# Layer norm's last groups shared with ScalarE and a second bank, first keys in another bank, matrix maximum first in the attention block

## The chip, the cores and the metric

The kernel runs on all 8 cores of one Trainium2 chip. Each pair of cores has one of four images; the two cores of a pair compute the same first block and then each its half of the tokens of the last stage (even or odd ones). The metric is the device time of the slowest core in microseconds, the median of several executions. The cores don't exchange data.

## The reference

Two layers on x of shape (4, 128, 64, 64). The first is an involution: a 7x7 kernel of dilation 2 for each pixel and each of 8 channel groups, made from the pixel itself. The second is an attention over windows of 64 tokens followed by a long causal convolution with 16 spectral filters. Cut to what matters here:

```python
x = x + involution(group_norm(x))               # 7x7, dilation 2, 8 groups
t = to_tokens(x)                                # (4, 4096, 128)
t = t + attention(ln_t(t), w_qkv, w_proj, b_proj)
t = t + stu(ln_t(t), sigma, phi, M_u, M_phi_plus, M_phi_minus, log_weights, gumbel)

def ln_t(v):                                    # the layer norm of both blocks below
    return (v - mean(v, -1)) / sqrt(var(v, -1) + 1e-5)

def attention(x):                               # windows of 64 tokens, 4 heads of 32
    q, k, v = split(x @ w_qkv.T)
    a = softmax(where(causal, q @ k.T * 32**-0.5, -10000.0))
    return (a @ v) @ w_proj.T + b_proj
```

## The kernel before, in words

Every engine has its own instruction stream, written out by hand, and semaphores between them; what stands in one stream runs in that order. The kernel has three stages, in blocks that end with a barrier of all engines: the setup, the involution with the first layer norm, and the attention with everything behind it.

**The end of the involution block.** The layer norm works on 8 groups `c` of 512 tokens, in rounds `r` (`norm(r)` in each stream). For a group, TensorE transposes four tiles of X from channels-first to tokens-first (`to_rows`, line 673) into one of three places of `psR`; VectorE takes statistics (`count`, line 943, and `find`, line 951); ScalarE takes the root (`take_root`, line 765); VectorE inverts it (line 956) and normalises four tiles of 128x128 out of PSUM into `rows` (line 961); TensorE transposes them back (`to_columns`, line 682) into `psB`, one bank of 512 columns; and ScalarE evacuates that into XN (`columns_out`, line 769). The places `rows`, `rstd` and `mv` have two slots, so group c waits for group c - 2. `psX` is the bank pair into which the involution's windows are transposed before, and it is idle in the last rounds.

**The start of the attention block.** It works on 8 chunks `c` of 512 tokens in steps `s` from -1 on: step s makes queries, keys and values of chunk s + 1, scores of chunk s, softmax of chunk s - 1, and turns (transposes) and weighs chunk s - 2. The PSUM tile `psZT` has four banks: `psQ` takes queries and then keys of the same chunk, `psT` (two banks) the turned probabilities, `psG` the values and projections. For one chunk the chain is: queries (line 1356) and keys (line 1362) on TensorE, each evacuated by ScalarE (lines 1701, 1717); values (line 1373); scores (line 1391), evacuated at line 1693; the causal mask by GpSimd (line 1322); on VectorE the row maximum and its subtraction (`shift`, lines 1873 and 1875); the exponential on ScalarE (line 1706); sum, reciprocal and product on VectorE (`normalise`, lines 1880 to 1884); `turn` on TensorE (line 1407).

Two scales are worked out beside it: one of the filters (`filters_weighed`, `largest_tap`, `filters_scaled`, lines 1918 to 1931) and one of the mixing matrices (`largest_matrix`, line 1910, over 4096 values a partition; `largest_of_matrices`, line 1971; `scale_of_matrices`, lines 1975 to 1977). Each needs a transpose and a broadcast by TensorE in between (lines 1486 and 1490 for the filters, 1510 and 1514 for the matrices), which use the banks of `psT`. The first turn waits for both scales, since it overwrites those banks.

Behind the attention come the second layer norm (its normalisation by ScalarE, line 1780), the spectra, and the long loop of filter products and mixdown (lines 1615 and 1633).

## Time and profile before

| | |
|---|---|
| median of 3 runs | 518.15 us (516.83 to 518.55) |
| profiled execution | 523.29 us, span of its slowest core (core 1) 521.7 us |
| spans of the 8 cores in it | 506.7 to 521.7 us |
| TensorE busy, core 1 | 422.4 us (81%) |
| VectorE, ScalarE, GpSimd busy | 345.6, 280.6, 147.0 us |
| end of the involution block, start of the attention block, core 1 | 175.4 us, 175.7 us |

A span runs from a core's first instruction to its last. All stretches below are in microseconds from the span's start, on core 1 unless a group says otherwise. PE is TensorE, DVE VectorE, ACT ScalarE, POOL GpSimd. A product of fp32 operands is shown as two passes, so one 128x512 product is a row with x2.

### The profile page before, as it was taken

To read this page: it belongs to the slowest core of one execution; us is meant where nothing else is said; L and a number is where in the kernel's file an instruction comes from. 1 tells how busy PE (TensorE), PEld (TensorE's weight loads), DVE (VectorE), ACT (ScalarE), POOL (GpSimd) and SP (SyncE) were. 2 spreads that over 40 slices of the span, in tenths; PEclk is the share of its full clock that TensorE was granted. 3 is DMA by queue.
4 is the path that set the end of the run, shared out by engine and by line. 5 is a ranking of instruction groups with operands and counts; after the bars stand their busy time and mean duration, and the time that the engine had idled before them with its cause. 6 is when DMAs were issued, how large, how long until landed. Compare 5 with 4: busy or idle time off the path is not lost.

```text
span 521.7 us, 15556 instructions; the slowest of 8 cores (506.7 to 521.7 us)
## 1 busy us (share of the span) xinstructions
PE 422.4 (81%) x6127; PEld 323.6 (62%) x6127; DVE 345.6 (66%) x577; ACT 280.6 (54%) x438; POOL 147.0 (28%) x151
## 2 busy tenths in 40 slices
PE   0235886978785598898748998799999999999997
PEld 0124674757574255455535433388888888888876
DVE  4688384867578378748784884867777777777602
ACT  0343572848643356556445982656666666666512
POOL 7389058685420055111200794000000000000000
PEclk9995798999888599989987999689999999999999
DMA  5400042333200001959995455989979899980002
GB/s 146 111 22 1 3 131 77 111 98 89 80 3 2 22 1 32 285 175 271 279 168 121 163 198 155 154 160 170 175 167 171 166 165 171 181 178 10 1 0 82
DMA packets 50338, 61.25 MB, mean 117 GB/s; under 512 B 6650, under 2 KB 45148, under 8 KB 47964
## 3 DMA queue, kind: packets, MB, share of 16 engines
q1 hardware_dynamic: 50268, 60.27, 50.6%
q8 instruction: 50, 0.82, 0.7%
q14 instruction: 20, 0.16, 0.1%
HBM read 40.33 MB, written 19.92 MB: 115 GB/s over the span
## 4 chain that ended last, share of the span: by engine, by line
PE 47%; DVE 8%; issue 5%; ACT 4%; DMA 1%; SPq 1%; POOL 0%; DVEq 0%; ACTq 0%; POOLq 0%
PE psZT L1633 24%; PE psS L1615 5%; PE psZT L1615 3%; PE psZT L1654 2%; PE psS L1497 2%; PE psZT L1356 1%; PE psZT L1438 1%; DVE shared L2097 1%; DVE red L1873 1%; PE psS L1391 1%; PE psZT L1407 1%; PE psS L1555 1%; PE psZT L1373 1%; DVE red L1880 1%; DVE f_m L1947 1%
## 5 line engine op out<-in xcount | busy, mean ns | idle before, releaser
L1633 PE MATMUL psZT<-shared,M 128*128 128x256 f16 x1152 | 141.7, 274 | 0.6 <-DVE shared L2097 0.6
L1633 PEld LDWEIGHTS psZT<-shared,M 128*128 128x128 f16 x1152 | 112.8, 98 | 15.7 <-issue 1.3
L2097 DVE SCALAR_TENSOR_TENSOR shared<-psS,scales,shared 128x1024 f16<-128x1024 f32 x64 | 81.3, 1281 | 32.2 <-ACT shared L1837 32.2
L1837 ACT ACTIVATE shared<-psS,scales 128x1024 f16<-128x1024 f32 x64 | 70.8, 1115 | 47.9 <-PE psS L1615 34.4
L2097 DVE SCALAR_TENSOR_TENSOR shared<-psZT,scales,shared 128x1024 f16<-128x1024 f32 x32 | 41.0, 1282 | 15.4 <-ACT shared L1837 15.3
L744 ACT ACTIVATE win<-psX 100x512 f32<-100x512 f32 x64 | 35.0, 593 | 23.5 <-PE psX L641 23.5
L1837 ACT ACTIVATE shared<-psZT,scales 128x1024 f16<-128x1024 f32 x32 | 35.7, 1115 | 22.0 <-PE psZT L1615 16.2
L1322 POOL TENSOR_SCALAR_AFFINE_SELECT shared<-shared 64x1024 f32<-64x1024 f32 x16 | 18.8, 1177 | 86.6 <-ACT shared L1693 85.9
L641 PE MATMUL psX<-weights,strip 128*100 128x128 f32 x256 | 39.2, 300 | 4.8 <-issue 2.5
L1615 PE MATMUL psS<-filt_room,U 96*128 96x256 f16 x256 | 39.9, 280 | 2.7 <-DMA U<-ufreq 2.2
L904 DVE COPY wide<-psW 100x1024 f32<-100x1024 f32 (+1 forms) x32 | 33.9, 1087 | 8.8 <-PE psW L625 7.3
L641 PEld LDWEIGHTS psX<-weights,strip 128*100 128x100 f32 x256 | 30.8, 141 | 7.7 <-issue 6.2
L625 PE MATMUL psW<-red,taps 98*128 98x64 f16 x512 | 22.5, 205 | 13.7 <-DVE wide L904 7.0
L553 POOL TENSOR_TENSOR M<-M 128x512 f32<-128x512 f32 x16 | 23.0, 1437 | 37.9 <-ACT M L756 37.9
L659 PE MATMUL psM<-wide,win 100*32 100x32 f32 x2048 | 26.5, 203 | 7.0 <-issue 4.5
L659 PEld LDWEIGHTS psM<-wide,win 100*32 100x32 f32 x2048 | 22.4, 115 | 14.4 <-issue 14.3
L1615 PEld LDWEIGHTS psS<-filt_room,U 96*128 96x128 f16 x256 | 25.2, 99 | 8.5 <-issue 4.9
L625 PEld LDWEIGHTS psW<-red,taps 98*128 98x128 f16 x512 | 19.5, 105 | 15.7 <-issue 15.0
L1615 PE MATMUL psZT<-filt_room,U 96*128 96x256 f16 x128 | 20.1, 280 | 2.2 <-DVE shared L2097 2.2
L1391 PEld LDWEIGHTS psS<-shared 32*64 32x64 f32 x512 | 8.0, 140 | 19.2 <-issue 19.0
L608 PE MATMUL psW<-strip,wrT 128*96 128x256 f32 x32 | 12.1, 538 | 8.3 <-POOL strip L543 8.3
L915 DVE SCALAR_TENSOR_TENSOR X<-psM,span_m,X 128x256 f32<-128x256 f32 x32 | 15.4, 481 | 5.1 <-PE psM L659 3.3
(242 smaller groups left out, 734.8 us busy)
## 6 DMA issues: line engine op xcount, KB each, us to landing
filt<-filt_room SPq DMA_DIRECT2D x16, 768.0 KB, 8.5
filt_room<-filt SPq DMA_DIRECT2D x48, 256.0 KB, 5.8
raw<-m_raw SPq DMA_DIRECT2D x16, 512.0 KB, 4.2
filt_room<-filt SPq DMA_DIRECT2D x48, 128.0 KB, 5.1
ufreq<-shared SPq DMA_DIRECT2D x48, 128.0 KB, 2.1
U<-ufreq SPq DMA_DIRECT2D x48, 128.0 KB, 3.1
U<-ufreq SPq DMA_DIRECT2D x48, 64.0 KB, 3.5
X<-x SPq DMA_DIRECT2D x4, 512.0 KB, 7.7
```

The lines of the kernel that those rows point to most:

```text
L553: nc.gpsimd.tensor_tensor(half_m[:, n % 2], part[:, 0:2], part[:, 2:4], ALU.add).then_inc(paired, 1)
L625: last = nc.tensor.matmul(psW[:, (cl + 1 + g) % 2, at * BLKS:(at + 1) * BLKS], taps_all[:, tap:tap + P], red[:, cl % 2, at * BLKS:(at + 1) ...
L641: last = nc.tensor.transpose(psX[0:WINP, nb * P:(nb + 1) * P], flat[:, nb, 40 * r:40 * r + WINP], ident[:])
L659: last = nc.tensor.matmul(bank[32 * ct:32 * ct + 32, :, r % 2 * 4:r % 2 * 4 + 4, nb * 4:nb * 4 + 4], win[:, r % 2, nb, 32 * ct:32 * ct + 3 ...
L744: nc.scalar.activation(win[:, r % 2, 4 * half:4 * half + 4].rearrange("p n c -> p (n c)"), psX[0:WINP, half * CH:(half + 1) * CH], ACT.Cop ...
L904: nc.vector.tensor_copy(band[:, cl % 2, :, g, 0:mine], src[:, :, 0:mine]).then_inc(w_out, 1)
L915: nc.vector.scalar_tensor_tensor(out=xv, in0=psM[:, q % 2, g * 256:(g + 1) * 256].rearrange("p (m x) -> p m x", m=8), scalar=span_m[:, 4 + ...
L1322: nc.gpsimd.affine_select(out=rows, in_=rows, compare_op=ALU.is_ge, fill=NEG, base=0, pattern=[[0, NPAIR * HEADS], [-1, WIN]], channel_mul ...
L1615: last = nc.tensor.matmul(slots_c[n % SLOTS_C][:, wl * COLS:(wl + 1) * COLS], U[0:ROWS_UF, s, w, q * P:(q + 1) * P], moving, start=True, s ...
L1633: last = nc.tensor.matmul(psZ[:, s, 0:2 * XS], M[:, mh, q, k * P:(k + 1) * P], Y[:, s, yh, q, 2 * k:2 * k + 2].rearrange("p r x -> p (r x) ...
L1837: nc.scalar.activation(dst, src, ACT.Copy, scale=scales[:, 0:1]).then_inc(y_hi, 1)
L2097: nc.vector.scalar_tensor_tensor(out=low, in0=src, scalar=scales[:, 0:1], in1=high, op0=ALU.mult, op1=ALU.subtract).then_inc(y_lo, 1)
```

## The change

It does three things. (1) Groups 5 and 7 of the first layer norm are normalised by ScalarE, as scale times value plus offset, where VectorE works out the offset (one product on 128x4); their tiles are transposed back into `psX` in place of `psB`, and evacuated from there. (2) The keys of chunk 0 go into the first bank of `psT`; so they don't wait for the evacuation of the queries. (3) VectorE's reduction over the matrices is the first thing in the attention block, the two transposes of the largest values stand behind step 0, and both broadcasts and both scales are made within step 1, on VectorE between shift and normalisation of chunk 0.

```diff
@@ -448,7 +448,18 @@
             psX = ps("psX1", [P, 2 * CH], st1)
 
             psR = psW[:].rearrange("p s (h i c) -> p (s h) i c", h=2, i=TILES)[:, 0:3]
-            psB = psW[:, 1, CH:2 * CH]
+
+            BY_SCALAR = (5, 7)
+            normed_s, offset_s = sem("ln_normed_s"), sem("ln_offset_s")
+
+            def normed_by(c):
+                if c in BY_SCALAR:
+                    return normed_s, BY_SCALAR.index(c) + 1
+                return normed, sum(n not in BY_SCALAR for n in range(c + 1))
+
+
+            def columns_bank(c):
+                return psX[:, 0:CH] if c in BY_SCALAR else psW[:, 1, CH:2 * CH]
             LAST_UNIT = 3
 
 
@@ -667,7 +678,7 @@
                     def to_rows(c):
                         pe.wait_ge(o_out, 2 + 4 * LAST_UNIT + c // 2 + 1)
                         if c >= 3:
-                            pe.wait_ge(normed, c - 2)
+                            pe.wait_ge(*normed_by(c - 3))
                         for i in range(TILES):
                             lo = c * CH + i * P
                             last = nc.tensor.transpose(psR[:, c % 3, i], X[:, 0, lo:lo + P], ident[:])
@@ -675,11 +686,13 @@
 
 
                     def to_columns(c):
-                        pe.wait_ge(normed, c + 1)
-                        if c:
-                            pe.wait_ge(back, c)
+                        pe.wait_ge(*normed_by(c))
+                        if c == BY_SCALAR[0]:
+                            pe.wait_ge(t_out, 16 * UNITS)
+                        elif c:
+                            pe.wait_ge(back, c - 1 if c > BY_SCALAR[0] else c)
                         for i in range(TILES):
-                            last = nc.tensor.transpose(psB[:, i * P:(i + 1) * P], rows[:, c % 2, i], ident[:])
+                            last = nc.tensor.transpose(columns_bank(c)[:, i * P:(i + 1) * P], rows[:, c % 2, i], ident[:])
                         last.then_inc(back_mm, 1)
 
                     def norm(r):
@@ -766,13 +779,23 @@
 
                     def columns_out(c):
                         act.wait_ge(back_mm, c + 1)
-                        nc.scalar.activation(XN[:, 0, 2 + c * CH:2 + (c + 1) * CH], psB, ACT.Copy).then_inc(back, 1)
+                        nc.scalar.activation(XN[:, 0, 2 + c * CH:2 + (c + 1) * CH], columns_bank(c), ACT.Copy).then_inc(back, 1)
+
+                    def normalise(c):
+                        act.wait_ge(offset_s, BY_SCALAR.index(c) + 1)
+                        act.wait_ge(back_mm, c - 1)
+                        for i in range(TILES):
+                            last = nc.scalar.activation(rows[:, c % 2, i], psR[:, c % 3, i], ACT.Identity,
+                                                        scale=rstd[:, c % 2, i:i + 1], bias=offset[:, c % 2, i:i + 1])
+                        last.then_inc(normed_s, 1)
 
                     def norm(r):
                         if 0 <= r - 3 < NCH:
                             take_root(r - 3)
                         if 0 <= r - 5 < NCH:
                             columns_out(r - 5)
+                        if r - 3 in BY_SCALAR:
+                            normalise(r - 3)
 
                     def unit(b, cl, another):
                         for r in range(8):
@@ -953,8 +976,14 @@
 
                     def normalise(c):
                         dve.wait_ge(rooted, c + 1)
+                        if c == BY_SCALAR[1]:
+                            dve.wait_ge(normed_s, 1)
                         nc.vector.reciprocal(rstd[:, c % 2], root[:, c % 2]).then_inc(inverted, 1)
                         dve.wait_ge(inverted, c + 1)
+                        if c in BY_SCALAR:
+                            nc.vector.scalar_tensor_tensor(out=offset[:, c % 2], in0=mv[:, c % 2, :, 0], scalar=-1.0, in1=rstd[:, c % 2],
+                                                           op0=ALU.mult, op1=ALU.mult).then_inc(offset_s, 1)
+                            return
                         if c >= 2:
                             dve.wait_ge(back_mm, c - 1)
                         for i in range(TILES):
@@ -1057,6 +1086,10 @@
             psS = ps("psS", [P, HEADS, CH], st2)
             psZT = ps("psZT", [P, 4, CH], st2)
             psQ, psT, psG = psZT[:, 0], psZT[:, 1:3], psZT[:, 3]
+
+
+            def keys_bank(c):
+                return psQ if c else psT[:, 0]
 
             filt_zero = sem("filt_zero")
             wave_T = sem("wave_T")
@@ -1358,8 +1391,9 @@
 
                     def keys(st):
                         c, s, b, n = st.chunk(1)
-                        pe.wait_ge(q_out, c + 1)
-                        nc.tensor.matmul(psQ[:], wqkvT[:, 1], XN[:, b, 2 + n * CH:2 + (n + 1) * CH], start=True,
+                        if c:
+                            pe.wait_ge(q_out, c + 1)
+                        nc.tensor.matmul(keys_bank(c), wqkvT[:, 1], XN[:, b, 2 + n * CH:2 + (n + 1) * CH], start=True,
                                          stop=True).then_inc(k_mm, 1)
 
                     def values(st):
@@ -1454,6 +1488,9 @@
                             scores(st, (3,))
                         if st.has(-2):
                             turn(st, (1,))
+                        if st.s == 1:
+                            filter_scale()
+                            matrix_scale()
                         if st.has(1):
                             keys(st)
                             values(st)
@@ -1556,13 +1593,9 @@
 
                     for i in range(-1, ALL):
                         step(Step(i))
-                        if i == -1:
+                        if i == 0:
                             largest_filter()
-                        if i == 0:
-                            filter_scale()
                             largest_matrix()
-                        if i == 1:
-                            matrix_scale()
 
 
                     last_but_one, last_one = Step(ALL), Step(ALL + 1)
@@ -1714,7 +1747,7 @@
                     def keys_out(st):
                         c, s, _, _ = st.chunk(1)
                         act.wait_ge(k_mm, c + 1)
-                        nc.scalar.activation(ks[:, s % 2], psQ[:], ACT.Copy).then_inc(k_out, 1)
+                        nc.scalar.activation(ks[:, s % 2], keys_bank(c), ACT.Copy).then_inc(k_out, 1)
 
                     def values_out(st):
                         c, s, _, _ = st.chunk(1)
@@ -1894,6 +1927,9 @@
                     def step(st):
                         if st.has(-1):
                             shift(st)
+                        if st.s == 1:
+                            filters_scaled()
+                            scale_of_matrices()
                         if st.has(-3):
                             add_projection(st)
                         if st.has(-1):
@@ -2038,14 +2074,11 @@
                         step(Step(i))
                         if i == -1:
                             chain(nc.vector.memset(h_n[:, 0:2], 0.0))
+                            largest_matrix()
                             filters_weighed()
+                        if i == 0:
                             largest_tap()
-                            largest_matrix()
-                            filters_scaled()
-                        if i == 0:
                             largest_of_matrices()
-                        if i == 1:
-                            scale_of_matrices()
                         if i in FILTERS_AT:
                             for n in FILTERS_AT[i]:
                                 filter_low(n)
```

On TensorE, the start of the attention block. Before (`wqkvT` and `ident` are parts of `weights`):

```order
L1356 MATMUL psZT<-XN,weights 128x512
L1362 MATMUL psZT<-XN,weights 128x512 [waits q_out]
L1373 MATMUL psZT<-weights,XN 64x64 x16
L1486 MATMUL psZT<-weights,phi_m 1x128 [waits phi_rowmax]
L1391 MATMUL psS<-shared 64x64 [waits k_out]
```

And of the change, to the keys of chunk 2:

```order
L1389 MATMUL psZT<-XN,weights 128x512
L1396 MATMUL psZT<-XN,weights 128x512
L1407 MATMUL psZT<-weights,XN 64x64 x16
L1425 MATMUL psS<-shared 64x64 [waits k_out]
...
L1407 MATMUL psZT<-weights,XN 64x64 x15
L1523 MATMUL psZT<-weights,phi_m 1x128 [waits phi_rowmax]
L1547 MATMUL psZT<-weights,rng 1x128 [waits m_rowmax]
...
L1425 MATMUL psS<-shared 64x64 x24
L1527 MATMUL psZT<-phi_m,weights 128x1 [waits phi_max]
L1551 MATMUL psZT<-rng,weights 128x1 [waits m_max]
L1396 MATMUL psZT<-XN,weights 128x512 [waits q_out]
```

The keys' product lost its wait, the filters' transpose went from ahead of scores 0 to behind values 1, and the two broadcasts stand ahead of keys 2.

On VectorE, from the start of the attention block to the normalisation of chunk 0. Before:

```order
L1924 TENSOR_REDUCE phi_m<-psZT 1x1 [waits phi_maxT]
L1910 TENSOR_REDUCE rng<-matrices 128x1
L1928 TENSOR_SCALAR phi_m<-psZT 128x1 [waits phi_bc]
...
L1971 TENSOR_REDUCE rng<-psZT 1x1 [waits m_maxT]
L1873 TENSOR_REDUCE red1<-shared 128x16 [waits masked]
L1875 TENSOR_TENSOR shared<-shared,red1 128x1024 [waits maxed]
L1880 TENSOR_REDUCE red1<-shared 128x16 [waits exped]
```

And of the change:

```order
L1946 TENSOR_REDUCE rng<-matrices 128x1 [waits scale_step]
L1954 TENSOR_TENSOR shared<-shared,sig_in 128x512 [waits phi_ld]
L1955 TENSOR_REDUCE phi_m<-shared 128x1 [waits scale_step]
L1960 TENSOR_REDUCE phi_m<-psZT 1x1 [waits phi_maxT]
L2007 TENSOR_REDUCE rng<-psZT 1x1 [waits m_maxT]
L1906 TENSOR_REDUCE red1<-shared 128x16 [waits masked]
L1908 TENSOR_TENSOR shared<-shared,red1 128x1024 [waits maxed]
L1964 TENSOR_SCALAR phi_m<-psZT 128x1 [waits phi_bc]
...
L2013 TENSOR_SCALAR scales<-rng 128x1 [waits scale_step]
L1913 TENSOR_REDUCE red1<-shared 128x16 [waits m_scaled,exped]
```

The long reduction went to the front, and seven small instructions went between shift and normalisation of chunk 0.

On ScalarE, the last rounds of the layer norm, of the change (before, roots at line 765 and evacuations at line 769 alternate, and the last three rows are evacuations):

```order
L778 ACTIVATE root<-mv,eps_col 128x4 [waits ln_found,ln_inverted]
L782 ACTIVATE XN<-psX1 128x512 [waits ln_back_mm]
L788 ACTIVATE wide<-psW1,offset,rstd 128x128 [waits ln_offset_s,ln_back_mm]
L788 ACTIVATE wide<-psW1,offset,rstd 128x128 x3
L782 ACTIVATE XN<-psW1 128x512 [waits ln_back_mm]
L782 ACTIVATE XN<-psX1 128x512 [waits ln_back_mm]
```

The four normalising instructions of group 7 stand ahead of the evacuation of group 6.

## Rows read from the trace of the kernel before

**Rows 1.** Windows: stretch, length, busy us of each engine, clock, DMA share, GB/s

```profile
340.00:504.00 164.00, 163.76 (x1488) 145.19 (x1487) 109.94 (x88) 97.80 (x97) 0.00 (x0) 0.99 0.76 135
```

**Rows 2.** Timeline, layer norm's end: start us, us, engine, line, operation, [idle before <-releaser]

```profile
167.84 0.89 DVE L943 BATCH_NORM_STATS2 bn_ln<-psW 128x6 f32<-128x128 f32 x4 [0.44 <-PE psW L673]
...
170.78 0.30 ACT L765 ACTIVATE root<-mv,eps_col 128x4 f32<-128x4 f32 x1 [2.45 <-DVE mv L951]
...
171.18 0.18 DVE L956 RECIPROCAL rstd<-root 128x4 f32<-128x4 f32 x1 [0.55 <-ACT root L765]
...
171.89 1.37 DVE L961 TENSOR_SCALAR wide<-psW,mv,rstd 128x128 f32<-128x128 f32 x4 [0.53 <-DVE rstd L956]
...
173.64 1.09 PE L682 MATMUL psW<-weights,wide 128*128 128x128 f32 x4 [0.84 <-ACT XN L769]
```

**Rows 3.** Timeline, start of the attention block

```profile
175.73 2.04 PE L1356 MATMUL psZT<-XN,weights 128*128 128x512 f32 x2 [1.00 <-PEq L513]
...
177.85 1.28 ACT L1701 ACT_TABLE_LOAD   x1 [2.43 <-PE psZT L1356]
...
179.89 2.04 PE L1362 MATMUL psZT<-XN,weights 128*128 128x512 f32 x2 [2.12 <-ACT shared L1701]
...
181.86 1.98 PE L1373 MATMUL psZT<-weights,XN 128*64 128x64 f32 x32
...
183.77 0.37 PE L1486 MATMUL psZT<-weights,phi_m 128*1 128x128 f32 x1
...
184.07 0.52 PE L1391 MATMUL psS<-shared 32*64 32x64 f32 x16
...
184.51 1.46 PE L1356 MATMUL psZT<-XN,weights 128*128 128x512 f32 x2
```

**Rows 4.** Timeline, from the matrices' reduction to the first turn

```profile
184.45 4.40 DVE L1910 TENSOR_REDUCE rng<-matrices 128x1 f32<-128x4096 f32 x1
...
188.00 2.37 POOL L1322 TENSOR_SCALAR_AFFINE_SELECT shared<-shared 64x1024 f32<-64x1024 f32 x2 [38.91 <-ACT shared L1693]
...
189.41 0.16 DVE L1928 TENSOR_SCALAR phi_m<-psZT 128x1 f32<-128x1 f32 x1 [0.56 <-PE psZT L1490]
...
190.60 0.27 DVE L1971 TENSOR_REDUCE rng<-psZT 1x1 f32<-1x128 f32 x1
...
190.80 1.20 DVE L1873 TENSOR_REDUCE red<-shared 128x16 f32<-128x1024 f32 x1
...
193.96 2.35 POOL L1322 TENSOR_SCALAR_AFFINE_SELECT shared<-shared 64x1024 f32<-64x1024 f32 x2 [0.25 <-POOL filt_room L1333]
...
194.58 1.22 DVE L1880 TENSOR_REDUCE red<-shared 128x16 f32<-128x1024 f32 x1 [1.25 <-ACT shared L1706]
...
197.40 0.15 DVE L1975 TENSOR_SCALAR rng<-psZT 128x1 f32<-128x1 f32 x1
...
198.25 1.22 DVE L1873 TENSOR_REDUCE red<-shared 128x16 f32<-128x1024 f32 x1 [0.17 <-DVE scales L1977]
198.33 0.63 PE L1407 MATMUL psZT<-weights,shared 128*128 128x128 f32 x4 [1.26 <-DVE scales L1977]
```

**Rows 5.** Timeline, queries of steps 4 and 5, core 1 (first two) and core 2

```profile
219.85 2.08 PE L1356 MATMUL psZT<-XN,weights 128*128 128x512 f32 x2
...
233.79 1.12 PE L1356 MATMUL psZT<-XN,weights 128*128 128x512 f32 x2
...
219.88 1.12 PE L1356 MATMUL psZT<-XN,weights 128*128 128x512 f32 x2
...
231.02 1.12 PE L1356 MATMUL psZT<-XN,weights 128*128 128x512 f32 x2
```

**Rows 6.** ScalarE in the second layer norm: groups by line, then timeline

```profile
L1770 ACT ACT_TABLE_LOAD x1 | 1.3, 1283 | 0.4 <-DVE mv L2000 0.4
...
274.66 1.50 ACT L1780 ACTIVATE shared<-psS,offset,rstd 128x128 f32<-128x128 f32 x4
...
276.74 0.16 DVE L2011 SCALAR_TENSOR_TENSOR offset<-mv,rstd 128x4 f32<-128x4 f32 x1
```

## The prediction

> **What bounds the kernel now.** I read the views in this order: the chain that ended last, the timeline of the slowest core around the edits, and the granted clock.
>
> From 340 to 504 us the mixing loop sets the pace: TensorE is busy for 163.76 of 164 us [rows 1]. The diff doesn't touch it, so a gain has to come from in front of it, as an earlier start. The two edited places lie there, one behind the other, and the chain of work passes through both.
>
> Place one is the end of the first block's layer norm, up to 175.7 us on core 1. Three engines hand groups of 512 tokens on, and none is busy throughout. The reader is to see three things there [rows 2]: the statistics of group 7 wait for TensorE at 167.84; the root of group 7 starts at 170.78; and the last transposes, at 173.64, start 0.84 us after TensorE came free, because the evacuation of group 6 has to empty their one bank first.
>
> Place two is the start of the attention block [rows 3]. Queries 0 take TensorE from 175.73 at the low clock. ScalarE then loads a table (1.28 us) before it can evacuate them, and keys 0, which want the same bank, start at 179.89, having waited 2.12 us. Scores 0 start at 184.07. From there the chain is mask (GpSimd, 188.00), shift (VectorE, 190.80), exponential, normalisation (194.58) and turn 0 (TensorE, 198.33) [rows 4]. At both ends of that chain stand small instructions of VectorE for the two scales.
>
> **Keys in a bank of their own: -2.40 us.** Keys 0 no longer wait for the queries' evacuation: the 2.12 us go. From the start of keys 0 to the start of scores 0 before is 184.07 - 179.89 = 4.18 us. Of this 0.30 us (183.77 to 184.07) is the transpose of the filters' largest values, which now stands behind step 0. So scores 0 start at 177.80 + 4.18 - 0.30 = 181.7, against 184.07: 2.4 us earlier. What could step in is the evacuation of keys 0 on ScalarE. The table load ends at 179.13 and the queries' evacuation near 179.8, when keys 0 now start; one more of its kind makes 180.5, before 181.7, so the cover is 1.2 us. Only chunk 0 uses the other bank.
>
> **The matrices' reduction first, scales in the shift's shadow: -0.35 us net.** The 4.40 us reduction at 184.45 [rows 4] now starts as the block does, near 175.9, and ends near 180.4. VectorE has nothing else there but the filters' weighing, and both TensorE transposes that need these two results now come after step 0. It costs nothing, and with 2.4 us of advance it would cost something if it stayed: it ends at 188.85, and shift 0 would like to start at 188.0. Four filter-scale instructions and a 0.27 us reduction stood in front of shift 0 before. The mask ends at 188.00 + 2.37 = 190.37 and the shift starts at 190.80, 0.43 us later, of which about 0.08 us is the hand-over. That gives -0.35 us. In the new place, behind shift 0, the filter scale costs 190.60 - 189.41 = 1.19 us and the matrix scale 198.25 - 197.40 = 0.85 us, 2.04 us together with starts. The gap there, while ScalarE does the exponential, is 1.25 us. So normalisation 0 is late by 0.8 us; but the matrix scale's 0.85 us, which stood between normalisation 0 and both turn 0 and shift 1, is gone. The two cancel. On TensorE two products of 1 column move ahead of keys 2, some 0.4 to 0.6 us; keys 2 are evacuated after the exponential on ScalarE anyhow, with about 1 us to spare.
>
> The mask of chunk 1 could be late next: GpSimd does mask 0, a memset and mask 1, which ends at 193.96 + 2.35 = 196.31 [rows 4], 1.9 us ahead of shift 1; it moves by 2.4 us and shift 1 by 2.7, so it remains hidden.
>
> **The clock: -0.2 us, between 0 and -1.3.** Core 1 stays at the low level through queries 1, which take 1.46 us [rows 3]; the same pair at 2.4 GHz takes 1.12 us [rows 5]. The level rises in the course of them, after TensorE has gone without a gap since 179.89. In the new order it runs without one from 175.73, so the rise should come nearer the block's start. If it does so for scores and queries 1 alone, that is worth 1.46 - 1.12 = 0.34 us and up to 0.15 us in the scores. If it also reaches values 0 (1.98 us at the low level [rows 3]) it is worth up to half of that, 0.8 us more. I take 0.2 us, since cores where the level had already risen there gain nothing from the first part.
>
> **ScalarE's share and two banks in the layer norm: 0, between -0.3 and +0.3 us.** For groups 5 and 7 VectorE's four instructions (1.37 us) become one small product (0.16 us), and ScalarE gets four; the nearest row, its normalisation in the second block, has 1.50 us for four [rows 6]. For group 5 nothing comes of it: VectorE waits 0.44 us for the rows of group 7 at 167.84, and TensorE sends them no sooner, since in front of them stands the transposition of group 4, which waits for a ScalarE evacuation that the edit leaves alone. So the root of group 7 remains at 170.78. Behind it: reciprocal at 171.18 for 0.18 us; the product at once or 0.53 us later, as the instruction behind that reciprocal starts now [rows 2], for 0.16 us [rows 6]; some 0.2 us of hand-over; 1.50 us on ScalarE; 0.15 us to TensorE. The last transposes start between 173.4 and 173.9, against 173.64. The bank's wait (0.84 us) is thus gone and a longer normalisation stands in its place. The transposes of group 6 come 1 us sooner, but their evacuation is queued behind ScalarE's new four instructions; it doesn't release the last ones any more. I take 0. The identity function needs no table of its own here: the second block's normalisation alternates roots and identities, and there is one load in front of all of it [rows 6].
>
> On that normalisation the Trainium skill (ScalarE: Activation LUTs, What ACT_TABLE_LOAD costs) says that every per-partition pointer operand adds about 93 ns to an activation of 186 ns plus 0.833 ns an element, and that neighbours overlap by 93 ns. By that the four would take an estimated 1.64 us and the end of this place would be 0.14 us later; the row has 1.50 us, so the trace is a little shorter.
>
> **Sum.** 0 - 2.4 - 0.35 - 0.2 = -2.95 us, say -2.9, with bounds of -2.4 and -4.3 from the terms. Behind turn 0 all of the attention block follows from the same chain, its stores and loads too, so I expect it to shift as one piece. The profiled execution took 523.29 us (span 521.7 and 1.6 around it); it would become 520.4. The median of the runs shown is 518.15, 5.1 us less than that execution, so the forecast is 515.2 us, 0.56% faster. A difference under about 0.3%, 1.6 us, can't be told from no change for this kernel.
>
> **Rivals.**
> First, the gain is given back by the clock (0.13). The level falls in waits, and not at the same place on all cores: the queries of step 4 start at 219.85 on core 1 and at 219.88 on core 2, at the low level on the one (2.08 us) and the high on the other (1.12 us), and the next step's queries follow at 233.79 and 231.02 [rows 5]. A fall there costs 233.79 - 231.02 = 2.8 us. The time is that of the slowest core; if the new phases give it one fall more, the result is 515.2 + 2.8 = 518.0, no change. Against it: the waits that the edit touches get shorter, none longer.
> Second, the same mechanism decides for slower (0.05): two falls more on the slowest core, at step 4 and at turn 0 or behind the block, 515.2 + 5.6 = 520.8. It takes more than 2.9 + 1.6 = 4.5 us of added low-level time before it shows as slower.
> Third, the shift gets lost in the attention block (0.05): the stores of the filters, whose rate a queue could set rather than the chain, would keep the end of that block where it is. It would leave the 0.3 us of nothing else, 517.8. Against it: each store waits for an evacuation which shifts too.
> Fourth, the clock rises earlier on all cores and falls less in the first turn (0.07): 2.4 + 0.35 + 1.3 + one fall avoided, 2.8, gives up to 6.8; the middle of it 513.
> The Trainium skill (TensorE: Matmul & The Clock Gate, What's actually happening) has the clock throttled by default and released by sustained activity; by that the gapless start speaks for the fourth, and rows 5 show its reverse side, a fall behind a wait.
>
> **How the numbers follow.** The forecast as summed holds 0.70: 513.9 to 515.7 by its bounds, and 513.2 to 516.5 with half the spread of the three runs shown, 0.8 us, on either side. With the fourth, faster has 0.77. No change: 0.13 + 0.05 = 0.18. Slower: 0.05. The range reaches down to half of the fourth and up to the first and third: 513.2 to 517.8.
>
> **What would show it.** In the changed kernel's profile, keys 0 directly behind queries 0 with no wait; scores 0 about 6.0 us after queries 0 begin, not 8.34; the 4.40 us reduction at the block's start; VectorE's seven scale instructions between shift 0 and normalisation 0, the latter no longer waiting for ScalarE; turn 0 about 19.8 us after queries 0, not 22.6; and between the start of group 7's root and queries 0 about 5 us, as now (175.73 - 170.78). It would be wrong if keys 0 waited for something else, if normalisation 0 came 2 us late, or if the time from turn 0 to the end of the attention block grew by more than 1 us.

## The result, and the profile after

The changed kernel takes 516.09 us (median of 20 executions, 513.47 at the lowest), the kernel before 519.82 us beside it on the same chip (median of 20, 516.22 at the lowest). The ratio is 0.9933, with a 95% interval from 0.9905 to 0.996: 0.67% faster, about 3.5 us, by 0.4 to 0.95%. The forecast was 515.2 us and 0.56%. Some executions of any kernel here run with cores of one half of the chip at a lower granted clock and take longer; the ratios leave them out, and e9, e10 and e11, which ran so nearly every time while the kernel before beside them never did, have no ratio.

**The page of the changed kernel.** Busy time of the engines on the slowest core, then the spans of the cores.

```profile
PE 422.3 (81%) x6127; PEld 324.8 (62%) x6127; DVE 345.5 (66%) x571; ACT 283.5 (55%) x446; POOL 146.8 (28%) x151
```

```profile
core 1: 508.1 us, clock 0.943
...
core 5: 520.1 us, clock 0.921
```

ScalarE has eight more instructions (446) and VectorE six fewer (571), the normalisation of two groups. The slowest core's span fell from 521.7 to 520.1 us only; as the cores of one execution lie between 508.1 and 520.1 us, I compare stretches below as means over the eight cores. Both profiled executions (523.29 us before, 521.68 after) were 3.5 to 6 us longer than the medians. The mixing loop is what it was:

```profile
340.00:502.00 162.00, 161.77 (x1480) 143.86 (x1478) 108.50 (x86) 97.82 (x97) 0.00 (x0) 1.00 0.76 136
```

This is the changed kernel's slowest core in a window that answers to [rows 1]: TensorE busy for 161.77 of 162 us. The gain came from in front of it, as it had to.

**The layer norm's end** in the changed kernel, core 1, timeline, to be held against [rows 2].

```profile
165.38 0.89 DVE L966 BATCH_NORM_STATS2 bn_ln<-psW 128x6 f32<-128x128 f32 x4 [0.73 <-PE psW L684]
...
168.36 0.30 ACT L778 ACTIVATE root<-mv,eps_col 128x4 f32<-128x4 f32 x1 [1.77 <-DVE mv L974]
...
168.83 0.18 DVE L981 RECIPROCAL rstd<-root 128x4 f32<-128x4 f32 x1 [0.62 <-ACT root L778]
...
169.12 0.16 DVE L984 SCALAR_TENSOR_TENSOR offset<-mv,rstd 128x4 f32<-128x4 f32 x1
169.44 1.51 ACT L788 ACTIVATE wide<-psW,offset,rstd 128x128 f32<-128x128 f32 x4 [0.29 <-DVE offset L984]
...
171.25 1.09 PE L695 MATMUL psX<-weights,wide 128*128 128x128 f32 x4 [1.98 <-ACT wide L788]
```

From the root to the last transposes it took 173.64 - 170.78 = 2.86 us before and 171.25 - 168.36 = 2.89 us now. The wait for the bank (0.84 us) is gone, and TensorE waits 1.98 us for ScalarE instead: 1.51 us for four instructions where VectorE took 1.37.

**The start of the attention block** in the changed kernel, core 1, timeline, against [rows 3, 4].

```profile
173.33 2.05 PE L1389 MATMUL psZT<-XN,weights 128*128 128x512 f32 x2 [1.00 <-PEq L524]
...
173.99 4.42 DVE L1946 TENSOR_REDUCE rng<-matrices 128x1 f32<-128x4096 f32 x1
...
175.17 1.91 PE L1396 MATMUL psZT<-XN,weights 128*128 128x512 f32 x2
175.46 1.28 ACT L1734 ACT_TABLE_LOAD   x1 [2.43 <-PE psZT L1389]
...
178.92 0.44 PE L1425 MATMUL psS<-shared 32*64 32x64 f32 x16
179.29 1.13 PE L1389 MATMUL psZT<-XN,weights 128*128 128x512 f32 x2
...
182.45 2.37 POOL L1355 TENSOR_SCALAR_AFFINE_SELECT shared<-shared 64x1024 f32<-64x1024 f32 x2 [33.32 <-ACT shared L1726]
...
184.91 1.22 DVE L1906 TENSOR_REDUCE red<-shared 128x16 f32<-128x1024 f32 x1 [0.69 <-POOL shared L1355]
...
189.41 1.22 DVE L1913 TENSOR_REDUCE red<-shared 128x16 f32<-128x1024 f32 x1 [0.17 <-DVE scales L2013]
...
192.46 0.63 PE L1441 MATMUL psZT<-weights,shared 128*128 128x128 f32 x4 [1.26 <-DVE shared L1917]
```

Keys 0 (175.17) have no wait; the table load runs beside them. The long reduction (4.42 us) stands at the block's start. Queries 1, at 179.29, take 1.13 us, the high level, where they took 1.46. The shift (184.91) follows the mask's end (184.82) by 0.09 us, not 0.43. Normalisation 0 (189.41) now waits for VectorE's own scales, not for the exponential. Turn 0 starts 192.46 - 173.33 = 19.13 us after queries 0; it was 22.60.

**Means over the eight cores**, one profiled execution each, us. The first column runs from the end of the last X addition on VectorE to the start of the root of group 7, the second from that root to queries 0; all others run from the start of queries 0 to the start of what they name.

| kernel | last addition to root 7 | root 7 to queries 0 | scores 0 | shift 0 | normalisation 0 | turn 0 | queries 7 | first convolution of the second block |
|---|---|---|---|---|---|---|---|---|
| before | 8.44 | 4.94 | 8.33 | 14.81 | 18.58 | 22.34 | 68.16 | 141.94 |
| after | 8.21 | 4.98 | 5.48 | 11.46 | 15.96 | 19.01 | 66.56 | 140.66 |

The gain at turn 0 is 3.33 us. At queries 7, some 46 us later, 1.60 us of it is left, and 1.28 us at the second block's first convolution. So the shift didn't pass through the block as one piece, and the experiments had two questions: which edit brings what, and what eats half of it. Between turn 0 and queries 7, 0.6 us goes between the queries of step 3 and those of step 4 (queries 5), and 1.0 us between these and queries 6, a stretch that grew from 12.08 to 13.08 us.

**Where it goes.** The changed kernel, core 4, step 4: TensorE's timeline, then three windows.

```profile
211.63 0.34 PE L1425 MATMUL psS<-shared 32*64 32x64 f32 x6 [0.85 <-DVE filt_room L1976]
213.72 0.50 PE L1425 MATMUL psS<-shared 32*64 32x64 f32 x10 [1.74 <-issue]
214.15 2.08 PE L1389 MATMUL psZT<-XN,weights 128*128 128x512 f32 x2
```

```profile
208.00:212.00 4.00, 3.12 (x79) 2.21 (x77) 3.45 (x7) 3.39 (x8) 0.19 (x1) 1.00 0.87 266
212.00:213.70 1.70, 0.00 (x0) 0.00 (x0) 1.70 (x3) 0.26 (x1) 0.00 (x0) 0.85 0.85 257
213.70:216.00 2.30, 2.29 (x12) 0.81 (x12) 1.44 (x2) 0.00 (x0) 0.00 (x0) 0.50 1.02 315
```

In the middle of 16 like products TensorE stops for 1.74 us, and the releaser is "issue": it waits for no semaphore that the trace shows, while the DMA engines are 85% busy. In the third window the granted clock is 0.50, so the level fell in that pause, and the queries take 2.08 us in place of 1.12. The same core before:

```profile
213.35 0.33 PE L1391 MATMUL psS<-shared 32*64 32x64 f32 x5 [0.86 <-DVE filt_room L1940]
214.61 0.43 PE L1391 MATMUL psS<-shared 32*64 32x64 f32 x11 [0.92 <-issue]
```

The pause was there already, with 0.92 us. The mean over the cores is 0.70 us before and 1.29 us after, and it ends between 39.7 and 44.9 us behind queries 0.

The DMA view shows a transfer beside each pause. The profile has a queue q8 for instructions, with 50 packets and 0.82 MB in all. One of them falls into the stretch 211.0 to 211.5 us on core 4 of the changed kernel:

```profile
q8 instruction: 1, 0.02, 11.1%
```

It starts at 211.21 us and takes 0.89, and TensorE goes on at 213.72, 1.62 us behind its end. On all 16 cores of the two kernels the pause ends 1.30 to 1.62 us behind the end of such a packet. All this happens while the queue of the filters' stores is full:

```profile
200.41 44.92 SPq L1310 DMA_DIRECT2D filt<-filt_room  x16
...
254.33 0.32 SPq L1179 DMA_DIRECT2D filt_room<-filt  x1
```

That is SP's queue on core 4 after the change: 16 stores from 200.41 to 245.33 us.

### The profile page after: what moved, and what is told of

Its sections match the earlier page's. It is cut to its first block, busy times and chain, and to the rows that moved or that the text cites. A ratio compares the mean times of both kernels' runs of the same rounds, so it can differ in the third digit from the quotient of the medians.

```text
span 520.1 us, 15560 instructions; the slowest of 8 cores (508.1 to 520.1 us)
## 1 busy us (share of the span) xinstructions
PE 422.3 (81%) x6127; PEld 324.8 (62%) x6127; DVE 345.5 (66%) x571; ACT 283.5 (55%) x446; POOL 146.8 (28%) x151
## 4 chain that ended last, share of the span: by engine, by line
PE 47%; DVE 7%; issue 5%; ACT 4%; DMA 1%; SPq 1%; POOL 0%; DVEq 0%; ACTq 0%; POOLq 0%
PE psZT L1666 24%; PE psS L1648 5%; PE psZT L1648 3%; PE psS L1534 2%; PE psZT L1687 2%; PE psZT L1441 2%; PE psZT L1472 1%; PE psZT L1389 1%; PE psZT L1407 1%; PE psS L1425 1%; DVE shared L2130 1%; ACT shared L1829 1%; PE psZT L1396 1%; ACT shared L1813 1%; DVE red L1906 1%
## 5 line engine op out<-in xcount | busy, mean ns | idle before, releaser
L652 PE MATMUL psX<-weights,strip 128*100 128x128 f32 x256 | 39.7, 304 | 4.0 <-ACT win L757 2.3
L619 PE MATMUL psW<-strip,wrT 128*96 128x256 f32 x32 | 13.2, 581 | 7.4 <-POOL strip L554 7.4
```

Source lines behind the costliest of these rows:

```text
L652: last = nc.tensor.transpose(psX[0:WINP, nb * P:(nb + 1) * P], flat[:, nb, 40 * r:40 * r + WINP], ident[:])
```

## The experiments

All times are against the kernel before, run beside them on the same chip (medians of it from 518.95 to 519.82 us). e5, e11 and e12 contain products whose result nothing reads; beyond that no kernel here leaves out or changes a part of the computation. The edits are shown in parts, as differences from the changed kernel, save for e7 (from e6), e8 (from the kernel before) and the combinations (from e7).

### One edit alone, or one left out

**Keys in a bank of their own, alone.** Two theories of what would then hold shift 0: the matrices' reduction, as the prediction's aside has it, or nothing.

```diff
-            BY_SCALAR = (5, 7)
+            BY_SCALAR = ()
...
+                        if i == -1:
+                            largest_filter()
                         if i == 0:
-                            largest_filter()
+                            filter_scale()
                             largest_matrix()
+                        if i == 1:
+                            matrix_scale()
```

> The kernel before with only the first keys in a bank of their own. From queries 0 to scores 0 (8.3 us on the cores of before, 5.0 to 5.6 in the changed kernel) all theories expect 5.0 to 5.6 us. From queries 0 to turn 0 (22.0 to 22.6 before, 18.5 to 19.2 changed) they differ. Theory A, the prediction's: the 4.40 us reduction stays where it was in time and now holds shift 0 back, so turn 0 comes 20.2 us or later after queries 0. Theory B: the reduction is itself released by TensorE's transpose behind values 0, which moves with the keys, so it moves too and turn 0 comes 19.3 to 19.5 us after queries 0, nearly all of the gain. Time against before: A ratio 0.996, B ratio 0.994.

Measured: 517.46 us, ratio 0.9962 (0.9931 to 0.9993). Scores 0 5.44 us after queries 0 (8.33), shift 0 11.69, turn 0 19.23. Core 2 of this kernel, timeline from scores 0 to shift 0:

```profile
180.63 0.37 PE L1425 MATMUL psS<-shared 32*64 32x64 f32 x16
...
180.81 0.28 DVE L1958 TENSOR_REDUCE phi_m<-psZT 1x1 f32<-1x128 f32 x1 [1.37 <-PE psZT L1520]
181.01 4.40 DVE L1944 TENSOR_REDUCE rng<-matrices 128x1 f32<-128x4096 f32 x1
...
184.08 2.37 POOL L1355 TENSOR_SCALAR_AFFINE_SELECT shared<-shared 64x1024 f32<-64x1024 f32 x2 [33.72 <-ACT shared L1727]
...
186.88 1.20 DVE L1907 TENSOR_REDUCE red<-shared 128x16 f32<-128x1024 f32 x1
```

The long reduction is not at a fixed time. In VectorE's order it stands behind a 0.28 us reduction that waits for TensorE's transpose, and TensorE runs that transpose behind values 0. It thus moves forward with the keys (181.01, 0.38 us behind scores 0, as 184.45 was behind 184.07 before [rows 3, 4]) and still ends before the mask does. The aside in the prediction was wrong: turn 0 comes at 19.23 us, not at 20.2 or later. This edit alone brings 3.1 us at turn 0. The ratio can't decide between the two theories (0.996 and 0.994); its interval holds both.

**The order of the matrices' reduction and the scales, alone.**

```diff
-            BY_SCALAR = (5, 7)
+            BY_SCALAR = ()
...
-                return psQ if c else psT[:, 0]
+                return psQ
```

> The kernel before with only the matrices' reduction first and the scales between shift 0 and normalisation 0. The prediction's term is 0.35 us: turn 0 at 21.9 to 22.2 us after queries 0 on the eight cores, against 22.0 to 22.6. Rival: the part is worth nothing without the earlier keys, 22.3 in the mean. Time the same within 0.3%.

Measured: 517.17 us, ratio 0.9963 (0.9928 to 0.9997). Scores 0 at 8.03 us (8.33): the transpose of the filters' values out of the way, 0.30 us. Shift 0 14.23 (14.81), normalisation 0 18.73 (18.58), turn 0 21.78 (22.34). So 0.56 us at turn 0, of which 0.30 us is the transpose that the prediction had booked under the keys, and 0.26 us the rest. The ratio is lower than the 0.3% expected at most, although queries 7 come no earlier (68.30 us, 68.16 before); what brings it is open.

**ScalarE's share and the two banks, alone.**

```diff
+                        if i == -1:
+                            largest_filter()
...
-                return psQ if c else psT[:, 0]
+                return psQ
```

> The kernel before with only the layer norm's edit (groups 5 and 7 on ScalarE, second bank). The prediction's term is 0: from the root of group 7 to queries 0 4.9 to 5.0 us as before, the root itself no earlier against the last involution products, queries 0 to turn 0 22.3 us as before. Rival: the edit also brings group 7's root forward, by up to 1 us. Time the same within 0.3%.

Measured: 519.07 us, ratio 0.9989 (0.9957 to 1.0021), no difference. Root 7 to queries 0 takes 4.95 us (4.94). The root of group 7 itself stands 7.92 us behind the last addition on three cores and 8.78 on five; before, it was 8.22 on four cores and 8.77 on three, with one between. The smaller value stands on the cores whose granted clock fell latest. Turn 0 comes at 22.67 us (22.34 before).

**All but the normalisation.**

```diff
-            BY_SCALAR = (5, 7)
+            BY_SCALAR = ()
```

> The changed kernel with the layer norm's edit undone. If that edit is worth nothing, the time is that of the changed kernel, ratio to before 0.993 (0.990 to 0.996), turn 0 18.5 to 19.2 us after queries 0. Rival: the edit is worth 1 us or more in either sense, which its ratio against that of the changed kernel and the stretch up to queries 0 would show.

Measured: 515.39 us, ratio 0.9912 (0.9871 to 0.9952), against 0.9933 (0.9905 to 0.996) for the full change: the two can't be told apart. Turn 0 at 18.93 us. Against e1, which differs by the order of the reduction alone, shift 0 is 0.32 us and turn 0 0.30 us earlier. From queries 0 on, e3 is the kernel before and e4 the changed one, so they are a second pair. It shows 3.74 us at turn 0, 1.98 us at queries 7 (68.16 and 66.18) and 2.98 us at the first convolution (142.68 and 139.70). So the loss up to queries 7 is there in both pairs, and how much of the advance is left at the convolution, 1.28 or 2.98 us, one execution of each can't say: the eight cores of the changed kernel alone lie between 136.75 and 145.68 us there.

### What eats the gain

**More products, so that the clock's level holds.** 14 products into an unused part of `psT` where TensorE waits in step 2, and 8 at the start of step 4.

```diff
+                    def fill(n):
+                        for _ in range(n):
+                            nc.tensor.transpose(psT[:, 1, 3 * P:4 * P], ident[:], ident[:])
...
+                        if st.s == 2:
+                            pe.wait_ge(phi_scaled, 1)
+                            fill(6)
+                        if st.s == 4:
+                            fill(8)
...
+                        if st.s == 2:
+                            fill(8)
```

> The changed kernel with 22 products of the identity on TensorE that nobody reads, in its waits ahead of scores 2 (6), turn 0 (8) and scores 4 (8). Theory: of the 3.3 us that turn 0 comes earlier after queries 0, half is lost again by queries 7 because the level falls in just these waits (turn 0 at the low level on 4 cores of 8, the queries of step 4 on 5 or 6). With the waits filled the falls go: turn 0 lasts 0.6 us and the queries of step 4 1.1 us on at least 6 cores, queries 0 to queries 7 takes 64 to 65 us (66.6 in the mean of the changed kernel), and the time is about 1.5 us below the changed kernel's, ratio to before 0.990. Rival: the falls aren't due to these waits, or the loss lies elsewhere; then queries 7 stay at 66 to 67 us and the time at ratio 0.993 or, with the products in the way, above.

Measured: 516.17 us, ratio 0.9936 (0.9904 to 0.9969): as without them. Queries 7 come at 65.82 us, between the theory's 64 to 65 and the rival's 66 to 67; the ratio is the rival's. The first convolution comes 1.8 us earlier (138.84), and the time doesn't show it. Core 1, TensorE's timeline at turn 0 and in step 4:

```profile
193.87 1.09 PE L1476 MATMUL psZT<-weights 128*128 128x128 f32 x8
195.00 0.63 PE L1441 MATMUL psZT<-weights,shared 128*128 128x128 f32 x4
...
215.84 0.43 PE L1458 MATMUL psZT<-shared 64*32 64x64 f32 x7 [2.50 <-issue]
```

The level holds at turn 0 on all eight cores (on four in the changed kernel it is low there). But TensorE's pause for its own instructions grew to 2.5 us in all (1.29), and most of what the clock gave went there. Two cores still run all of step 4's queries at the low level.

**The filters' stores held back.** If the pause comes from the DMA engines being full of stores, it should go when the stores wait.

```diff
                         sp.wait_ge(filt_zero, 3)
+                        sp.wait_ge(s_out, 5)
```

> The changed kernel with SyncE's stores of the filters held back until scores 4 are evacuated. In the changed kernel TensorE waits for nothing but its own instructions ahead of step 4, 0.6 to 1.7 us on the eight cores (mean 1.29; before 0.70), while the DMA engines are over 90% busy with these stores. Theory: the instructions' load queues behind the stores; with the stores later the wait is 0.4 us or less on at least 6 cores, the queries of step 4 are at the low level on fewer cores than 5, and queries 7 come 65.5 us or sooner after queries 0 (66.6). Price: the stores end some 10 us later, and the loads of the filters behind them. If the theory is right and these loads aren't waited for, ratio to before 0.991; if they are, 0.995 or above. Rival: the instruction wait is the same without the stores, and the ratio 0.993.

Measured: median 537.51 us, 518.44 in the profiled execution; the kernel before 518.95 beside it. I read only traces here. Core 4, TensorE in step 4:

```profile
209.27 0.37 PE L1426 MATMUL psS<-shared 32*64 32x64 f32 x16 [0.86 <-DVE filt_room L1977]
209.57 1.12 PE L1390 MATMUL psZT<-XN,weights 128*128 128x512 f32 x2
```

The 16 products run in one piece, the queries at the high level. On all eight cores there is no instruction pause of 0.3 us or more (mean 0.00, was 1.29) and none has low-level queries in step 4 (five had). The instruction packet that started 37.3 to 39.5 us behind queries 0 in the changed kernel starts at 33.2 to 34.7 us here, with the DMA engines all but idle (share 0.00 to 0.03), and TensorE isn't yet through with what it has. Queries 7 come at 62.44 us, 4.1 us earlier than in the changed kernel: more than the whole gain at turn 0. But core 1 shows where that ends, first in SP's queue and then on ScalarE:

```profile
217.72 38.60 SPq L1311 DMA_DIRECT2D filt<-filt_room  x16
...
267.45 0.32 SPq L1179 DMA_DIRECT2D filt_room<-filt  x1
```

```profile
289.39 0.60 ACT L1830 ACTIVATE shared<-psS 128x512 f16<-128x512 f32 x1 [11.30 <-DMA ufreq<-shared]
```

The stores end at 256.32 us and the loads behind them in the same queue start late; ScalarE waits 11.30 us for a store further back, and the first convolution comes at 144.65 us in the mean (140.66). The work didn't vanish; it moved behind the block.

### A shorter layer norm, and combinations

**Two banks by turns and another order on VectorE, without ScalarE.** Groups 4 and 6 go through the second bank, and the statistics of the next group come ahead of the normalisation of the last.

```diff
-            BY_SCALAR = (5, 7)
+            BY_SCALAR = ()
...
-                return psX[:, 0:CH] if c in BY_SCALAR else psW[:, 1, CH:2 * CH]
+                return psX[:, 0:CH] if c in (4, 6) else psW[:, 1, CH:2 * CH]
...
+                        if 8 <= r < NCH + 2:
+                            find(r - 2)
```

> The changed kernel with another edit of the layer norm in place of its own: no group on ScalarE, groups 4 and 6 transposed back into the second bank (so that none of the last four waits for the evacuation just ahead of it), and VectorE takes the statistics of groups 6 and 7 to the end before it normalises groups 5 and 6. Theory: what sets this place is the order, in which the root of group 7 waits for the normalisation of group 6 and the transposition of group 4 for an evacuation; from the last involution product's addition to queries 0 (13.2 us in the mean in the changed kernel, 13.4 before) it takes 12.0 us or less. Rival: these hand-overs overlap with others, and it takes 12.8 us or more.

Measured: 515.28 us, ratio 0.9915 (0.9882 to 0.9948). The root of group 7 came 7.14 us behind the last addition (8.21), but root to queries 0 took 5.82 (4.98). Together 12.96 us, against 13.19 in the changed kernel and 13.38 before. The theory wanted 12.0 us or less; the rival, with 12.8 or more, holds.

**The same, with group 5 on ScalarE.**

```diff
-            BY_SCALAR = ()
+            BY_SCALAR = (5,)
```

> The same as the run with banks and order, and group 5 alone normalised by ScalarE. Theory: freeing VectorE of four 128x128 instructions is worth something only once its order and the bank are out of the way; the stretch from the last addition to queries 0 is 0.5 us or more shorter than in that run, 11.5 us or less. Rival: ScalarE's 1.50 us delays the root of group 6 as much, and the stretch is the same or longer.

Measured: 514.14 us, ratio 0.9907 (0.9875 to 0.9939), the fastest of all, although its interval overlaps that of the changed kernel. Last addition to queries 0 12.05 us: 0.91 us less than in e6, where 0.5 or more was expected, but not the 11.5 or less that the theory named. Core 1, timeline:

```profile
164.80 1.51 ACT L788 ACTIVATE wide<-psW,offset,rstd 128x128 f32<-128x128 f32 x4 [0.88 <-DVE offset L984]
...
166.85 0.31 ACT L778 ACTIVATE root<-mv,eps_col 128x4 f32<-128x4 f32 x1
...
168.57 1.37 DVE L990 TENSOR_SCALAR wide<-psW,mv,rstd 128x128 f32<-128x128 f32 x4 [0.18 <-DVE rstd L981]
...
170.19 1.09 PE L695 MATMUL psW<-weights,wide 128*128 128x128 f32 x4 [0.54 <-DVE wide L990]
...
172.29 1.19 PE L1391 MATMUL psZT<-XN,weights 128*128 128x512 f32 x1 [1.01 <-PEq L524]
```

ScalarE normalises group 5 in time that VectorE needs for the statistics of later groups; the last normalisation is VectorE's 1.37 us, and TensorE waits 0.54 us for it. Here ScalarE's share pays, since it is taken from the engine that sets the pace of that place and not laid at its end.

**The kernel before, with the table loaded early.** One activation ahead of ScalarE's loop pulls the load forward; keys 0 keep their bank.

```diff
+                    nc.scalar.activation(phi_m[:, 5:6], eps_col[:], ACT.Exp)
```

> The kernel before, with an exponential of one column ahead of the attention block's first evacuation on ScalarE, so that the table is loaded while queries 0 run. It tells what the keys' wait consisted of. Theory: keys 0 wait only for the 0.6 us evacuation and its hand-overs, scores 0 come 7.0 to 7.1 us after queries 0 (8.34 before, 5.0 to 5.6 with keys in their own bank), ratio to before about 0.9975, of which 3 rounds tell little. Rival: the load starts no earlier, and scores 0 stay at 8.3 us.

Measured: 519.14 us, ratio 0.9999 (0.9962 to 1.0036). Core 0:

```profile
172.06 1.28 ACT L1798 ACT_TABLE_LOAD   x1 [0.27 <-PEq L513]
172.10 2.05 PE L1356 MATMUL psZT<-XN,weights 128*128 128x512 f32 x2 [1.01 <-PEq L513]
...
174.99 2.05 PE L1362 MATMUL psZT<-XN,weights 128*128 128x512 f32 x2 [0.84 <-ACT shared L1701]
```

The load now lies beside queries 0, and the wait of keys 0 is 0.84 us instead of 2.12; scores 0 come at 7.06 us (8.33), 1.27 us earlier, the load's own 1.28. Turn 0 is 1.01 us earlier (21.33), queries 7 are not (68.34 against 68.16), and all eight cores run step 4's queries wholly or partly at the low level (1.49 to 2.08 us). The ratio's interval is 1.9 us to either side, so this run can't tell an advance of 1 us from nothing.

**Combinations.** e7 with the stores held back, the same with 14 of the extra products in step 2, and e7 with these alone.

```diff
+                        sp.wait_ge(s_out, 5)
...
+                        if st.s == 2:
+                            pe.wait_ge(phi_scaled, 1)
+                            fill(6)
...
+                        if st.s == 2:
+                            fill(8)
```

> The run with order, banks and group 5 on ScalarE (median 514.1 us, ratio 0.9907), with the filters' stores held back until scores 4 are evacuated. If both gains add, 0.988 to 0.990; if the stores' delay costs as much as it brings, 0.991.

> The same, with the 14 products of the identity ahead of scores 2 and turn 0 that keep TensorE's level up there, but none ahead of step 4. Turn 0 lasts 0.6 us on all cores; if the low level at turn 0 is what costs, queries 7 come 0.5 us or more sooner after queries 0 than in the run without, and the ratio falls by 0.001. Rival: TensorE waits for VectorE there anyhow, and nothing changes.

> The run with order, banks and group 5 on ScalarE (ratio 0.9907), with the 14 products of the identity ahead of scores 2 and turn 0, and the stores of the filters where the changed kernel has them. Theory: no turn 0 at the low level on any core, but the instruction wait ahead of step 4 grows from 0.93 us in the mean by about the time by which TensorE is earlier, since the instructions come when the stores let them; so queries 0 to queries 7 stays within 0.7 us of that run's 64.8 us and the ratio within 0.002 of 0.9907. Rival: the low level at turn 0 is what costs, and queries 7 come at 63.5 us or sooner, ratio 0.988 or below.

Measured: e10 537.54 us (535.48 at the lowest), 537.95 in the profiled execution; e11 536.46 us, 517.71 in the profiled execution; e12 516.92 us, ratio 0.9949 (0.9924 to 0.9974). Queries 7 came at 62.34, 61.33 and 64.65 us, the first convolution at 145.32, 144.51 and 141.98. No time shows that either fix makes the kernel faster; e12's ratio missed the 0.9907 by 0.004, where 0.002 was expected at most, though its interval overlaps that of e7. With the extra products the level holds at turn 0 on all cores, and the pause ahead of step 4 is there again in e12, on core 1 and with 2.68 us in the mean (0.93 in e7):

```profile
211.51 0.43 PE L1460 MATMUL psZT<-shared 64*32 64x64 f32 x7 [2.50 <-issue]
```

## Why the prediction was right in its time, and where it missed

**Keys, -2.4 us: right.** Scores 0 came at 5.48 us after queries 0 where about 6.0 was expected and 8.33 was before. Of the 2.85 us, 2.12 are the wait and 0.30 the transpose. Another 0.33 us the sum didn't have: it let keys 0 start 2.07 us after queries 0 (177.80), but a product that waits for nothing starts sooner. On all eight cores keys 0 follow queries 0 by 1.84 us, and values 0 follow keys 0 by 1.84 instead of 1.97, at the low level in both kernels. The clock gives only the last 0.10 us. e8 splits the wait: 1.28 us were the table load, 0.84 us the evacuation behind it.

**The reduction, "it would cost something if it stayed": wrong.** The step that failed is "it ends at 188.85, shift 0 would like 188.0", an end read off as if it were fixed. e1 left it in its place, and it moved with the keys, since a TensorE transpose behind values 0 releases what stands ahead of it.

**Reduction and scales, -0.35 us net: right.** Forecast were -0.35 us at shift 0; e4 against e1 shows -0.32. Normalisation 0 minus shift 0 went from 3.78 to 4.50 us, +0.72 for +0.8; turn 0 minus normalisation 0 from 3.75 to 3.05, -0.70 for -0.85. The net at turn 0 is -0.30.

**The clock, -0.2 us: right.** The level now rises 4.2 to 6.1 us behind queries 0, where it rose at 8.0 to 9.5. That is worth 0.10 us ahead of scores 0, and 0.06 us between scores 0 and queries 1 and 0.11 us from these to the next scores, in the mean. Of the 3.33 us at turn 0, 2.42 us are the wait and the transpose, 0.33 the closer products, 0.30 the order, and the 0.28 left fit the level. The reason was the one given: TensorE runs without a gap from queries 0 on, and queries 1 take 1.13 us on core 1. The Trainium skill (TensorE: Matmul & The Clock Gate, What's actually happening) has activity release the throttle; the trace agrees.

**Layer norm, 0 us: right in value, not in every step.** Root 7 to queries 0 is 4.98 us where 4.94 was, the new normalisation takes 1.51 us for the 1.50 of [rows 6], and e3 and e4 find no difference in the time. But "the root of group 7 remains at 170.78" failed by a little: on the cores whose clock fell latest it stands 7.93 us behind the last addition, not 8.22. VectorE is rid of group 5's 1.37 us, and 0.29 us of that reaches the root.

**"I expect it to shift as one piece": wrong.** This was the largest miss. By the prediction's own test (turn 0 to the block's end must not grow by over 1 us) it fell: turn 0 to the first convolution grew from 119.60 to 121.65 us, 2.05 us, and turn 0 to queries 7 alone by 1.73 (e3 to e4: 0.76 and 1.77 us). Two things take it. TensorE's pause for instructions grew from 0.70 to 1.29 us, and the stretch behind step 4's queries by 1.0 us; these run at the low level on five cores where they did on four. How much of that is the change and how much the one execution stays open, as e3, with the attention block of before, has them wholly or partly at the low level on seven cores and a mean pause of 0.81 us, and e4, with the block of the change, on five and 1.10 us. These are parts of two rivals at once: the first (a fall of the clock at step 4) and the third (the stores). The third had its mechanism wrong: the stores don't hold the chain through their queue; they fill the DMA engines while TensorE's instructions are late. e9 shows that both effects hang on the stores, since without them in that stretch both are gone on all eight cores. The pause is a late instruction transfer: it ends 1.3 to 1.6 us behind the end of an instruction packet on every core, and goes when that packet comes early. That the stores hold the packet back follows from the runs that hold the stores back, since no row shows when it was asked for. The Trainium skill (Runtime: NRT & Kernel Launch, Instruction fetch mechanics) says that each sequencer brings its instructions by a DMA queue of its own in blocks of 16 KiB, and that the cost of a new block is mostly hidden. The trace agrees on the queue and the size (0.82 MB in 50 packets). By this the cost would be hidden here too; the traces have pauses of 0.36 to 2.8 us in the open.

**The sum.** -2.95 us was forecast, 3.5 us were timed, and 515.2 us stand against 516.09. That it fits is partly luck: 0.33 us more from the closer products, and then a loss of 1.7 us up to queries 7 that the sum didn't have. In the profiled executions the advance at the first convolution is 1.28 us (2.98 from e3 to e4), in the timed ones the whole gain is about 3.5 (2.1 to 4.9). One profiled execution of each kernel can't say which falls of the clock are typical, and it stays open whether more of the advance comes through as a rule, or whether behind that point more is won.

## What to carry to other kernels

When an instruction of a waiting engine is read off as a fixed obstacle, ask first what released it; if the answer is the work that is being moved, it moves too. An advance won in one place is worth what survives the next stretch where another resource is full: look there, before the sum, for pauses that no semaphore explains, for the DMA share beside them and for the packets of the instruction queue. Work given to an idle engine pays in the middle of a pipeline (e7, queries 0 come 0.91 us earlier than in e6) and not at its end, where its slower pace replaces the wait that it removed (e3, nothing).

## What the runs showed of the hardware that I had not expected

- TensorE can stand still for 0.4 to 1.7 us (2.8 with added products) in the middle of like products with no semaphore behind it, while 16 stores of 768 KB each keep the DMA engines about 80% busy or more. It goes on 1.3 to 1.6 us behind the end of a packet of the instruction queue. With the stores later, it doesn't stop there (e9, e10: no pause of 0.3 us or more); in e11 seven cores stop for 0.5 to 0.6 us at 52 us, where the stores then run.
- A product that waits for nothing starts 1.84 us behind the last one (128x512, fp32, low level), although that one's row is 2.04 us long. A start read off as the end of the row before is 0.2 us late.
- Products added to hold the clock (22 in e5, 14 in e12) did hold it at turn 0 on all cores, and the pause for instructions grew from 1.29 to 2.51 us and from the 0.93 of e7 to 2.68. No gain shows in the time: 0.9936 for 0.9933, and 0.9949 for the 0.9907 of e7.
- The length of the pause doesn't decide the level behind it. One of 0.92 us was followed by step 4's queries at the low level (2.08 us), just as one of 1.74 us was; e7, with pauses of 0.93 us in the mean, has no core at the low level there, and e8, with 1.26 us, has all eight wholly or partly at it.
